# Cross-attention and ternary FFN on one core: the first context in rows and turned on TensorE, the last batch's projection and scores in three passes over 12-bit parts

## The chip, the cores and the metric

The kernel runs on one core of a Trainium2 chip, in one launch. The metric is the device time of an execution in microseconds (us). The kernel before was run three times on the chip, and one more execution was recorded by the hardware profiler.

## What is computed

Four batches of 512 rows. `x` is 512 wide, the context 256 wide; the projections give 128 columns; the FFN has 2048 hidden columns.

```python
query = ctx @ Wq.T + bq                       # per batch, 512 x 128
key   = ctx @ Wk.T + bk
attention = softmax(query @ key.T, axis=-1)   # 512 x 512
x = x + layernorm(x) @ attention.T            # "bln,bmn->blm"
w1q, w2q = ternary(w1), ternary(w2)           # clip(round(w / mean|w|), -1, 1)
h = gelu(layernorm(x) @ w1q.T + b1)
x = x + h @ w2q.T + b2
```

The softmax is sharp and its arguments are large, so that query, key and scores are wanted at float32's accuracy. That is why the kernel computes them with float32 matmuls and all else with float16 operands, split in a high and a low part where accuracy asks for it.

## The kernel before

Every engine has a program of its own, written out by hand in the order in which it is to run; semaphores are the only link between them. Nothing is scheduled by a tool: an instruction waits for its semaphores, and all behind it on its engine waits too.

**The head.** SyncE's queue (SP) loads the context of batch 0 as four quarters (`load_ctx`, L243) of 256-byte pieces, laid out so that VectorE (DVE) can turn 32x32 blocks: `turn_ctx` (L760) gives `ctxT`, the context with its 256 columns on partitions. After that come x of batch 0, the two biases bq and bk (L308, L309), context and x of batch 1, the 8 MB of weights, and the rest. ScalarE's queue (ACT) loads Wq and Wk and b1. TensorE (PE) runs ten filler matmuls (`warm_up`, L426), turns Wq and Wk through the identity (L555), turns b1's 16 rows (L559), runs four more fillers, and waits for `WT_done` and `ctxT_ready`. `project(0)` (L430) is four float32 matmuls of 128 x 512, two for the query (s=0) and two for the key (s=1). ACT adds the biases while it copies to `qkT` (`copy_qk`, L641), and `scores(0)` (L439) is four float32 matmuls of 128 x 512. Then `project(1)`, the transposes of xn and probs of batch 0 on PE (`turn_xn` L446, `turn_probs` L457), `scores(1)`, `turn_xn(1)`, `attend(0)` (L475, 12 float16 matmuls for each of four tiles), `turn_probs(1)`, `attend(1)`, `project(2)` and `scores(2)`.

**b1 and the weights' scales.** `b1_columns` (DVE, L858) copies the turned b1 and sums its absolute values, `total(B1)` (PE, L470) adds over partitions by a matmul with ones, and `scale_gelu` (DVE, L868) makes the scale of the hidden values out of it. For w1 and w2 ACT sums absolute values by chunks (`sum_abs`, L691), DVE adds the chunks (`abs_rows`, L847), PE totals, DVE makes the scale (`quantiser_scale`, L851), GpSimd (POOL) scales and rounds each chunk (`round_weights`, L389), DVE clips (`quantise`, L880), and SP turns the result by DMA.

**The body.** `hidden(b, g)` (L499) is 32 float16 matmuls, four groups a batch; `first_output` (L515) and `output(b, t)` (L530) 32 float16 matmuls per tile. In the stage of batch 1, `attend(2)` lies between the hidden groups. After `hidden(1, 3)` comes `project(3)`, then `output(1, 0)`, scores of tiles 0 and 1, `output(1, 1)`, scores of tiles 2 and 3, `output(1, 2)`, `output(1, 3)`. The context of batch 3 was turned long before, on DVE (L993). POOL normalises x for attention (`layernorm`, L352) and for the FFN (`layernorm2`, L363), divides the probabilities (`normalise_probs`, L376) and adds b2 (`add_b2`, L382).

Two waits matter below. `attend(0)` waits for `exp_done` of batch 1, since it writes the bank that held those scores:

```python
attend(0, lambda t: pe.wait_ge(exp_done, NT + t + 1), [0, 1])
```

and `scores(1)` waits for `xn0_read`, which DVE's `low_turned_xn(0)` raises after `moments(1)`:

```python
moments(1)
low_turned_xn(0)
low_turned_probs(0)
maximum(1, 0)
```

Of the kernel before, what the change touches and what calls it, by code (L numbers as in the profile page):

```python
# [9 lines left out]
F16 = mybir.dt.float16  # L10
U8 = mybir.dt.uint8
# [10 lines left out]
WARM_UP_2 = 4  # L22
ROUND = 1.5 * 2.0 ** 23


def xattn_ffn(nc, x, ctx_in, Wq, bq, Wk, bk, w1, b1, w2, b2, out):
# [20 lines left out]
    with ExitStack() as stack:  # L47
# [18 lines left out]
        ctx_sb = sb("ctx_sb", [P, L // R, C // Q])  # L66
        ctxT = sb("ctxT", [P, NC, L])
        qkT = sb("qkT", [P, 2, L])
        WT = sb("WT", [P, 2, NC, H])
        abs_out = sb("abs_out", [P, CH], U8)  # L70
# [65 lines left out]

        def turned_half(b, n):
            return turned[min(b, EARLY)][:, n * ST:(n + 1) * ST].rearrange("p (v j t) -> p v j t", v=2, j=ND)
# [11 lines left out]
        W_here, b1_here, bqk_here, ctx_here = sem("W_here"), sem("b1_here"), sem("bqk_here"), sem("ctx_here")  # L150
        x_here = [sem(f"x_here{b}") for b in range(B)]
# [11 lines left out]
        rstd2_done, x2n_done = sem("rstd2_done"), sem("x2n_done")  # L163
        scaled, rounded = sem("scaled"), sem("rounded")
# [3 lines left out]
        WT_ready, b1T_ready, total_ready = sem("WT_ready"), sem("b1T_ready"), sem("total_ready")  # L168
        qk_ready, scores_ready = sem("qk_ready"), sem("scores_ready")
# [12 lines left out]
        xn0_read = sem("xn0_read")  # L182
        ctxT_ready, b1_col_done, b1_abs_done = sem("ctxT_ready"), sem("b1_col_done"), sem("b1_abs_done")
        stats_done, mv_done = sem("stats_done"), sem("mv_done")
        stats2_done, mv2_done = sem("stats2_done"), sem("mv2_done")
        max_done, inv_done, x2_done, y_done = sem("max_done"), sem("inv_done"), sem("x2_done"), sem("y_done")
        abs_row_done, total_read, inv_scale_done = sem("abs_row_done"), sem("total_read"), sem("inv_scale_done")
# [16 lines left out]
        def qk_bank(b, s):  # L204
            return ps_t[s] if b in (1, EARLY) else ps_e[s]
# [36 lines left out]
        def _(sp):  # L242
            def load_ctx(b):  # L243
                if b:
                    sp.wait_ge(ctxT_ready, b)
                for q in range(Q):
                    sp.dma_start(ctx_sb[q * R:(q + 1) * R], ctx_view[b, q]).then_inc(ctx_here, 16)  # L247
# [97 lines left out]
        def _(pool):  # L345
# [52 lines left out]

            nc.gpsimd.memset(ident[:], 0.0).then_inc(ident_zero, 1)
# [16 lines left out]
            add_b2(1)  # L416
            layernorm2(2)
            layernorm(3)
# [6 lines left out]
        def _(pe):  # L425
            def warm_up(times):  # L426
                for _ in range(times):
                    nc.tensor.matmul(ps_e[0][:], gT_lo[:, 0, 0:P], gT_lo[:, 0], start=True, stop=True)
# [9 lines left out]

            def scores(b, tiles, free):  # L439
                pe.wait_ge(qkT_done, 2 * b + 2)  # L440
# [16 lines left out]
            def turn_probs(b):  # L457
                pe.wait_ge(probs_done, NT * b + NT)
                for j in range(NT):
                    if b:  # L460
                        pe.wait_ge(bank_read[j], N_PROBS1)
                    elif j < 2:
                        pe.wait_ge(qkT_done, 2 + j + 1)
                    elif j == 3:
                        pe.wait_ge(total_read, B1 + 1)
# [33 lines left out]
            def hidden(b, g):  # L499
                if g == 0:  # L500
                    pe.wait_ge(x2T_here[b], 32 if b else 64)
                for t in range(4):
                    if b == 0 and t % 2 == 0:
                        pe.wait_ge(w1T_here[2 * g + t // 2], 16)
                    if b == 0 and g == 0 and t == 3:
                        pe.wait_ge(total_read, W2 + 1)
# [42 lines left out]
            warm_up(WARM_UP)  # L549
# [8 lines left out]
            pe.wait_ge(b1_here, 16)  # L558
            nc.tensor.transpose(ps_e[3][:, 0:NF], b1_rows[:], ident[0:NF, 0:NF]).then_inc(b1T_ready, 1)  # L559
            warm_up(WARM_UP_2)  # L560
            pe.wait_ge(WT_done, 1)
            project(0, lambda s: None)

            total(B1, ps_t[3])
# [516 lines left out]
```

## Time and profile before

| | |
|---|---|
| three runs, us | 313.17, 311.74, 312.80 (median 312.8) |
| the profiled execution, us | 312.49 |
| its span, first to last instruction, us | 310.7 |
| PE busy | 303.9 us, 98% of the span, 1401 matmul records |
| PE weight loads (beside the matmuls) | 144.2 us, 46% |
| DVE busy | 153.7 us, 49% |
| ACT busy | 143.9 us, 46% |
| POOL busy | 109.2 us, 35% |
| DMA | 32.24 MB, mean 104 GB/s |

Line numbers (L435) are those of the kernel before. A record is one instruction on the chip; a float32 matmul of the program leaves two matmul records, a float16 one leaves one. "Idle before" in a row is how long that engine had stood still, with what released it. The chain is the sequence of work that ended last, followed back from the last instruction. SPq and ACTq are the sequencers that issue DMAs; the time in such a row is that of the issue, and the landing is told apart.

### The profile page before, as it was taken

What the parts mean: (1) busy time and instruction counts of PE and PEld (TensorE: products, weight loads), DVE (VectorE), ACT (ScalarE), POOL (GpSimd) and SP (SyncE); (2) the same over time, 40 slices, a digit from 0 to 9 for tenths busy, and PEclk for the clock granted to TensorE, in tenths of its full rate; (3) what the DMA queues carried; (4) which work ended last, traced back from release to release, by engine and by line L of the source; (5) the groups of instructions that cost most, each with busy time, mean ns of one, the idle gap of its engine ahead of it and who ended that gap; (6) DMA issues with size and microseconds to landing.
All of it is one profiled execution on the core that took longest, in us unless ns stands there. A gap on an engine that the chain in (4) does not pass through costs nothing.

```text
span 310.7 us, 3674 instructions
## 1 busy us (share of the span) xinstructions
PE 303.9 (98%) x1401; PEld 144.2 (46%) x1401; DVE 153.7 (49%) x295; ACT 143.9 (46%) x253; POOL 109.2 (35%) x111
## 2 busy tenths in 40 slices
PE   6799999999999999999999999999999999999996
PEld 3366544444444444444444444444444444444455
DVE  0888896764598853755308342445433003442101
ACT  2179998577723506542654604545440017762000
POOL 0276339999979960000903620000650000000000
PEclk9999999999999999999999999999999999999999
DMA  7899999674653992000032854000034100000011
GB/s 174 237 381 408 361 277 205 131 135 103 121 104 63 155 228 105 2 0 0 0 70 54 166 103 154 0 0 0 2 69 115 56 34 0 0 2 0 34 49 54
DMA packets 66706, 32.24 MB, mean 104 GB/s; under 512 B 59504, under 2 KB 60032, under 8 KB 66176
## 3 DMA queue, kind: packets, MB, share of 16 engines
q1 hardware_dynamic: 66368, 31.73, 40.4%
q10 hardware_dynamic: 320, 0.27, 0.4%
q8 instruction: 11, 0.18, 0.2%
q14 instruction: 7, 0.06, 0.1%
HBM read 15.21 MB, written 4.19 MB: 62 GB/s over the span
## 4 chain that ended last, share of the span: by engine, by line
PE 96%; DMA 2%; DVE 1%; SPq 0%; ACT 0%; issue 0%
PE ps_t L511 36%; PE ps_e L536 24%; PE ps_e L494 13%; PE ps_e L525 9%; PE ps_e L443 5%; PE ps_e L435 2%; PE ps_e L543 2%; PE ps_t L435 2%; DMA ctx_sb<-in_ctx 2%; PE ps_t L467 1%; PE ps_e L454 1%; PE ps_t L454 1%; SPq L247 0%; DVE ctxT L764 0%; ACT qkT L644 0%; DVE x_sb L1055 0%
## 5 line engine op out<-in xcount | busy, mean ns | idle before, releaser
L511 PE MATMUL ps_t<-x2T,w1T 128*128 128x512 f16 x512 | 112.1, 379 | 0.0
L706 ACT ACTIVATE ps_t<-ps_t,b_col 128x512 f32<-128x512 f32 x64 | 42.5, 665 | 96.6 <-PE ps_t L511 96.6
L511 PEld LDWEIGHTS ps_t<-x2T,w1T 128*128 128x128 f16 x512 | 50.1, 98 | 60.7 <-issue 0.6
L900 DVE SCALAR_TENSOR_TENSOR gT_lo<-ps_t,h_scale,gT_hi 128x512 f16<-128x512 f32 x64 | 45.1, 746 | 66.2 <-ACT gT_hi L711 66.2
L536 PE MATMUL ps_e<-w_raw,gT_hi 128*128 128x512 f16 x176 | 66.7, 379 | 0.0
L536 PE MATMUL ps_e<-w_raw,gT_lo 128*128 128x512 f16 x176 | 66.7, 379 | 0.0
L349 POOL TENSOR_TENSOR rstd<-var_eps,minus_half 128x4 f32<-128x4 f32 (+1 forms) x9 | 8.5, 947 | 99.7 <-DVE neg_mean L813 99.7
L711 ACT ACTIVATE gT_hi<-ps_t,h_scale 128x512 f16<-128x512 f32 x64 | 40.3, 684 | 0.0
L906 DVE SCALAR_TENSOR_TENSOR x_sb<-ps_e,h_unscale,x_sb 128x512 f32<-128x512 f32 x15 | 11.0, 748 | 57.9 <-PE ps_e L536 54.6
L536 PEld LDWEIGHTS ps_e<-w_raw,gT_lo 128*128 128x128 f16 x176 | 17.2, 98 | 21.4 <-issue 1.0
L536 PEld LDWEIGHTS ps_e<-w_raw,gT_hi 128*128 128x128 f16 x176 | 17.2, 98 | 21.1 <-issue 0.7
L525 PE MATMUL ps_e<-w_raw,gT_hi 128*128 128x512 f16 x64 | 24.3, 379 | 0.0
L525 PE MATMUL ps_e<-w_raw,gT_lo 128*128 128x512 f16 x64 | 24.3, 379 | 0.0
L494 PE MATMUL ps_e<-w_raw 128*128 128x512 f16 x96 | 21.7, 379 | 0.0
L387 POOL TENSOR_TENSOR x_sb<-x_sb,b_sb 128x512 f32<-128x512 f32 x16 | 21.0, 1343 | 0.0
L379 POOL TENSOR_SCALAR probs<-probs,row_inv 128x512 f32<-128x512 f32 x16 | 14.7, 935 | 17.3 <-DVE row_inv L809 17.3
L393 POOL TENSOR_SCALAR w_raw<-w_raw,inv_scale 128x1024 f32<-128x1024 f32 x16 | 20.8, 1301 | 0.0
L650 ACT ACTIVATE probs<-ps_e,row_max 128x512 f32<-128x512 f32 x16 | 10.9, 686 | 15.0 <-DVE row_max L804 14.7
L396 POOL TENSOR_SCALAR w_raw<-w_raw 128x1024 f16<-128x1024 f32 x16 | 17.2, 1074 | 1.4
L698 ACT ACTIVATE abs_out<-w_raw 128x1024 uint8<-128x1024 f32 x16 | 17.1, 1066 | 0.4
L443 PE MATMUL ps_e<-qkT 128*128 128x512 f32 x32 | 14.7, 598 | 0.7 <-ACT qkT L644 0.7
L494 PEld LDWEIGHTS ps_e<-w_raw 128*128 128x128 f16 x96 | 9.4, 98 | 11.3
(86 smaller groups left out, 290.9 us busy)
## 6 DMA issues: line engine op xcount, KB each, us to landing
w_raw<-in_L_ffn_w SPq DMA_DIRECT2D x8, 1024.0 KB, 14.7
x_sb<-in_x SPq DMA_DIRECT2D x4, 1024.0 KB, 7.5
out<-x_sb SPq DMA_DIRECT2D x15, 256.0 KB, 2.6
ctx_sb<-in_ctx SPq DMA_DIRECT2D x16, 128.0 KB, 3.2
b_sb<-in_L_ffn_b SPq DMA_DIRECT2D x1, 256.0 KB, 7.2
w_raw<-w_raw SPq DMA_TRANSPOSE x16, 3.8
out<-x_sb SPq DMA_DIRECT2D x2, 128.0 KB, 1.7
x2n<-in_L_xattn_Wq ACTq DMA_DIRECT2D x1, 128.0 KB, 3.0
```

What stands on the lines that cost most here:

```text
L387: nc.gpsimd.tensor_tensor(x_sb[:, b, t], x_sb[:, b, t], b2_sb[:], ALU.add).then_inc(b2_added, 1)
L393: nc.gpsimd.tensor_scalar(src, src, inv_scale[:, m:m + 1], ROUND, ALU.mult, ALU.add).then_inc(scaled, 1)
L396: nc.gpsimd.tensor_scalar(chunk_whole(m, c), src, -ROUND, 1.0, ALU.add, ALU.mult).then_inc(rounded, 1)
L443: nc.tensor.matmul(scores_bank(b, t)[:], qkT[:, 0, t * P:(t + 1) * P], qkT[:, 1], start=True, stop=True).then_inc(scores_ready, 1)
L494: mm = nc.tensor.matmul(attn_bank(b, t)[:], xnT(b)[:, u, j, t * P:(t + 1) * P], probsT(b)[:, v, j], start=(n == 0 and j == 0), stop=(n == ...
L511: mm = nc.tensor.matmul(ps_t[t][:], w1T[:, k, j], x2T[:, b % 2, v, :, j], start=(v == 0 and j == 0), stop=(v == 1 and j == ND - 1))
L525: mm = nc.tensor.matmul(y_bank(0, t)[:], part[:, k, t * P:(t + 1) * P], w2T[:, k], start=(k == 0 and part is gT_hi), stop=(k == NF - 1 and ...
L536: mm = nc.tensor.matmul(y_bank(b, t)[:], part[:, k, t * P:(t + 1) * P], w2T[:, k], start=(k == 0 and part is gT_hi), stop=(k == NF - 1 and ...
L698: nc.scalar.activation(abs_out[:], flat[:, c * CH:(c + 1) * CH], ACT.Abs, accum_out=abs_sum[:, m, c:c + 1]).then_inc(abs_done, 1)
L706: nc.scalar.activation(ps_t[t][:], ps_t[t][:], ACT.Gelu, scale=1.0 / LN_SCALE, bias=b1_col[:, k:k + 1]).then_inc(gelu_done, 1)
L711: nc.scalar.activation(gT_hi[:, k], ps_t[t][:], ACT.Identity, scale=h_scale[:, 0:1]).then_inc(gT_hi_done, 1)
L900: nc.vector.scalar_tensor_tensor(out=gT_lo[:, k], in0=ps_t[t][:], scalar=h_scale[:, 0:1], in1=gT_hi[:, k], op0=ALU.mult, op1=ALU.subtract) ...
```

## The change

1. The context of batch 0 comes in rows of 1 KB, in two DMAs, each with its own semaphore; PE turns it (8 transposes through the identity into ps_t0 and ps_t1), and DVE copies it to `ctxT` in two halves. The projection of batch 0 (`first_projection`) takes half k=0 for key and query first, then half k=1, into ps_t2 and ps_t3.
2. ACT copies the key of batch 0 first, then 128 columns of the query, then the other 384 (`copy_first_qk`); the first tile of scores waits for the first two only.
3. bq and bk are loaded on ACT's queue, between Wk and b1, no longer on SP's behind x.
4. The four later fillers on PE are gone. b1 is turned after `project(1)`; `b1_columns` comes before `moments(1)` on DVE. `total(B1)` comes after the first tile of `attend(1)`, with `total(W1)` right behind it (before: `total(W1)` ahead of that tile). `scale_gelu` and `abs_rows(W1)` move back on DVE; `quantiser_scale(W1)` comes after `low_x2(0, (0, 1))`.
5. For the last batch, Wq and Wk, the context and the projected query and key are each cut in two parts: the upper 12 bits of the mantissa's word (`& -(1 << 12)`) and the rest, of type float32r. DVE cuts (`cut_W`, `cut_ctx`, `split_qk`), POOL writes the upper part and, for W and the context, the lower one by subtraction. The projection and the scores are then sums of three products, upper by upper, upper by lower, lower by upper: 12 and 12 matmuls of 128 x 512 with float32r operands for 4 and 4 of float32.
6. `kernel()` builds with `dynamic_dma_scratch_size=4096`.

```diff
@@ sync
+            def load_ctx0():
+                rows = ctx_in[0].rearrange("(t p) c -> p t c", p=P)
+                for h in range(2):
+                    sp.dma_start(ctx0_rows[:, 2 * h:2 * h + 2], rows[:, 2 * h:2 * h + 2]).then_inc(ctx0_here[h], 16)
...
-            load_ctx(0)
+            load_ctx0()
             load_x(0)
-            sp.dma_start(bqk[:, 0:1], bq.rearrange("(p a) -> p a", a=1)).then_inc(bqk_here, 16)
-            sp.dma_start(bqk[:, 1:2], bk.rearrange("(p a) -> p a", a=1)).then_inc(bqk_here, 16)
             load_ctx(1)
@@ gpsimd
+            def split_W():
+                pool.wait_ge(W_cut_done, 1)
+                flat = W_parts[:].rearrange("p v s k h -> p v (s k h)")
+                nc.gpsimd.tensor_scalar(flat[:, 0], W_cut, 1.0, None, ALU.mult).then_inc(W_parts_done, 1)
+                nc.gpsimd.tensor_tensor(flat[:, 1], WT[:].rearrange("p s k h -> p (s k h)"), W_cut,
+                                        ALU.subtract).then_inc(W_parts_done, 1)
...
             add_b2(1)
+            split_W()
+            split_ctx()
             layernorm2(2)
+            upper_qk()
             layernorm(3)
@@ tensor
+            def first_projection():
+
+                for h in range(2):
+                    pe.wait_ge(ctx0_here[h], 16)
+                    for k in range(NC):
+                        for t in (2 * h, 2 * h + 1):
+                            mm = nc.tensor.transpose(ps_t[k][:, t * P:(t + 1) * P], ctx0_columns[:, t, k], ident[:])
+                        if h == 1:
+                            mm.then_inc(ctx0T_ready, 1)
+                pe.wait_ge(WT_done, 1)
+                pe.wait_ge(ctx0T_done, 1)
+                for s in (1, 0):
+                    nc.tensor.matmul(qk_bank(0, s)[:], WT[:, s, 0], ctxT[:, 0], start=True, stop=False)
+                pe.wait_ge(ctxT_ready, 1)
+                for s in (1, 0):
+                    nc.tensor.matmul(qk_bank(0, s)[:], WT[:, s, 1], ctxT[:, 1], start=False,
+                                     stop=True).then_inc(qk_ready, 1)
...
+            PARTS = ((0, 0), (0, 1), (1, 0))
+
+            def project_by_parts(free):
+                pe.wait_ge(W_parts_done, 2)
+                pe.wait_ge(ctx_parts_done, 2)
+                for s in range(2):
+                    free(s)
+                    for n, (u, v) in enumerate(PARTS):
+                        for k in range(NC):
+                            mm = nc.tensor.matmul(qk_bank(LAST, s)[:], W_parts[:, u, s, k], ctx_parts[:, v, k],
+                                                  start=(n == 0 and k == 0), stop=(n == 2 and k == NC - 1))
+                    mm.then_inc(qk_ready, 1)
+
+            def scores_by_parts(tiles, free):
+                pe.wait_ge(qk_upper_done, 1)
+                pe.wait_ge(qk_lower_done, 1)
+                for t in tiles:
+                    free(t)
+                    for n, (u, v) in enumerate(PARTS):
+                        mm = nc.tensor.matmul(scores_bank(LAST, t)[:], qk_parts[:, u, 0, t * P:(t + 1) * P],
+                                              qk_parts[:, v, 1], start=(n == 0), stop=(n == 2))
+                    mm.then_inc(scores_ready, 1)
...
+            attend(1, lambda t: pe.wait_ge(x2_done, t + 1), [0])
+            pe.wait_ge(bank_read[2], N_PROBS1 + 1)
+            total(B1, ps_t[2])
             pe.wait_ge(bank_read[3], N_PROBS1 + 1)
             total(W1, ps_t[3])
-            attend(1, lambda t: pe.wait_ge(x2_done, t + 1), range(3))
+            attend(1, lambda t: pe.wait_ge(x2_done, t + 1), [1, 2])
@@ scalar
+            act.dma_start(bqk[:, 0:1], bq.rearrange("(p a) -> p a", a=1)).then_inc(bqk_here, 16)
+            act.dma_start(bqk[:, 1:2], bk.rearrange("(p a) -> p a", a=1)).then_inc(bqk_here, 16)
             act.dma_start(b1_rows[:], b1_view).then_inc(b1_here, 16)
@@ vector
+            def cut(out_t, in_t, done):
+                nc.vector.tensor_scalar(out_t.bitcast(I32), in_t.bitcast(I32), UPPER_BITS, None,
+                                        ALU.bitwise_and).then_inc(done, 1)
...
+            def split_qk():
+                dve.wait_ge(qkT_done, 2 * B + 1)
+                dve.wait_ge(ctx_parts_done, 2)
+                flat = qkT[:].rearrange("p s l -> p (s l)")
+                cut(qk_cut, flat, qk_cut_done)
+                dve.wait_ge(qk_cut_done, 1)
+                nc.vector.tensor_tensor(qk_parts[:, 1].rearrange("p s l -> p (s l)"), flat, qk_cut,
+                                        ALU.subtract).then_inc(qk_lower_done, 1)
```

`split_ctx` and `upper_qk` on POOL are written as `split_W` is, over 128 x 1024 values; `cut_ctx` on DVE waits for `W_parts_done`, since both cuts use the same buffer.

How the order changes at three places. First PE's program from its start, where `ps_t<-ctxT,WT` is a projection, `ps_e<-qkT` the scores, and x4 counts matmuls of the program. Before:

```order
L428 MATMUL ps_e<-gT_lo 128x512 x10
L555 MATMUL ps_e<-ident,x2n 128x128 x4
L559 MATMUL ps_e<-ident,ones 128x16
L428 MATMUL ps_e<-gT_lo 128x512 x4
L435 MATMUL ps_e<-ctxT,WT 128x512 x4
L473 MATMUL ps_t<-abs_row,ones 128x1
L443 MATMUL ps_e<-qkT 128x512 x4
L435 MATMUL ps_t<-ctxT,WT 128x512 x4
L454 MATMUL ps_e<-ident,xn 128x128 x16
```

Now:

```order
L634 MATMUL ps_e<-gT_lo 128x512 x10
L640 MATMUL ps_e<-ident,x2n 128x128 x4
L477 MATMUL ps_t<-ident,ctx_sb 128x128 x8
L483 MATMUL ps_t<-ctxT,WT 128x512 x2
L486 MATMUL ps_t<-ctxT,WT 128x512 x2
L525 MATMUL ps_e<-qkT 128x512 x4
L494 MATMUL ps_t<-ctxT,WT 128x512 x4
L651 MATMUL ps_t<-ident,ones 128x16
L536 MATMUL ps_e<-ident,xn 128x128 x16
```

Eight transposes of the context came in, b1's transpose (`ident,ones`) moved behind the projection of batch 1, and four fillers and the total of b1 left this stretch.

Second, DVE over the same stretch, before (`b_col` and `b_abs` are `b1_columns`, `stats<-x_sb` is `moments`):

```order
L764 STREAM_TRANSPOSE ctxT<-ctx_sb 128x16x2x32
L860 COPY b_col<-ps_e 128x16
L861 MEMSET ones 128x128
L863 TENSOR_SCALAR b_abs<-b_col 128x16
L866 TENSOR_REDUCE abs_row<-b_abs 128x1
L818 BN_STATS stats<-x_sb 128x6 x4
```

Now, the context's two copies at the start, and the stretch from the first inverses to the moments of batch 1:

```order
L856 COPY ctxT<-ps_t 128x512 x2
L936 BN_STATS stats<-x_sb 128x6 x4
...
L927 RECIPROCAL row_inv<-row_sum 128x1 x3
L978 COPY b_col<-ps_t 128x16
L979 MEMSET ones 128x128
L981 TENSOR_SCALAR b_abs<-b_col 128x16
L984 TENSOR_REDUCE abs_row<-b_abs 128x1
L936 BN_STATS stats<-x_sb 128x6 x4
L939 BN_AGGR mv<-stats 128x2 x4
```

The four instructions on b1 moved from ahead of the moments of batch 0 to ahead of those of batch 1, and their input now comes from a PE instruction behind `project(1)`.

Third, POOL between the b2 sum of batch 1 and the layernorm of batch 3, now:

```order
L410 TENSOR_TENSOR x_sb<-x_sb,b_sb 128x512 x4
L425 TENSOR_SCALAR W_parts<-ctx_sb 128x512
L426 TENSOR_TENSOR W_parts<-WT,ctx_sb 128x512
L432 TENSOR_SCALAR parts<-ctx_sb 128x1024
L433 TENSOR_TENSOR parts<-ctxT,ctx_sb 128x1024
L372 TENSOR_TENSOR rstd<-var_eps,minus_half 128x4
L396 TENSOR_SCALAR x2n<-x_sb,neg_mean,rstd 128x512 x4
L438 TENSOR_SCALAR parts<-ctx_sb 128x1024
L372 TENSOR_TENSOR rstd<-var_eps,minus_half 128x4
```

Before, the `x_sb<-x_sb,b_sb` row was followed at once by `rstd`, `x2n` and the next `rstd`; the five rows that write `W_parts` and `parts` are new.

## Rows read from the trace of the kernel before

**Rows 1.** Page, parts 1 and 2: engines' busy time, and granted clock by slices.

```profile
PE 303.9 (98%) x1401; PEld 144.2 (46%) x1401; DVE 153.7 (49%) x295; ACT 143.9 (46%) x253; POOL 109.2 (35%) x111
...
PEclk9999999999999999999999999999999999999999
```

**Rows 2.** The chain that ended last, in order: start us, us, what.

```profile
9.28 3.69 PE ps_e L435 x8
...
13.73 3.70 PE ps_e L443 x8
...
20.86 1.75 PE ps_e L454 x16
...
55.67 0.12 PE ps_t L473 x2
...
59.32 27.63 PE ps_t L511 x128
...
152.56 3.43 PE ps_e L435 x8
...
162.90 1.72 PE ps_e L443 x4
```

**Rows 3.** Timeline of the head: start us, us, engine, line, operation [idle before].

```profile
1.17 4.21 PE L428 MATMUL ps_e<-gT_lo 128*128 128x512 f16 x10 [1.17 <-DVE gT_lo L910]
...
5.22 0.63 PE L555 MATMUL ps_e<-ident,x2n 128*128 128x128 f32 x4
...
7.24 1.04 PE L428 MATMUL ps_e<-gT_lo 128*128 128x512 f16 x4
7.88 1.25 DVE L764 STREAM_TRANSPOSE ctxT<-ctx_sb 128x1024 f32<-128x1024 f32 x1 [6.76 <-DMA ctx_sb<-in_ctx]
9.05 0.14 DVE L860 COPY b_col<-ps_e 128x16 f32<-128x16 f32 x1
...
9.43 0.17 DVE L866 TENSOR_REDUCE abs_row<-b_abs 128x1 f32<-128x16 f32 x1
...
10.49 2.47 DVE L818 BATCH_NORM_STATS2 stats<-x_sb 128x6 f32<-128x512 f32 x4 [0.89 <-DMA x_sb<-in_x]
...
12.99 0.69 ACT L644 ACTIVATE qkT<-ps_e,bqk 128x512 f32<-128x512 f32 x1 [0.96 <-PE ps_e L435]
```

**Rows 4.** DMA issues of the head: KB each, us from issue to landing.

```profile
bqk<-in_L_xattn_bk SPq DMA_DIRECT2D x1, 0.5 KB, 6.9
```

**Rows 5.** Timeline of DVE and of ACT's exponentials, 19 to 28 us.

```profile
19.08 2.45 DVE L818 BATCH_NORM_STATS2 stats<-x_sb 128x6 f32<-128x512 f32 x4
...
26.89 1.87 DVE L804 TENSOR_REDUCE row_max<-ps_e 128x1 f32<-128x512 f32 x3
...
27.61 0.68 ACT L650 ACTIVATE probs<-ps_e,row_max 128x512 f32<-128x512 f32 x1
```

**Rows 6.** Timeline of DVE, 41 to 44 us.

```profile
41.68 0.69 DVE L829 SCALAR_TENSOR_TENSOR x_sb<-ps_e,x_sb 128x512 f32<-128x512 f32 x1 [0.33 <-PE ps_e L494]
...
43.43 0.16 DVE L813 TENSOR_SCALAR neg_mean<-mv 128x2 f32<-128x2 f32 x1
```

**Rows 7.** SP's issues by time, then an issue's landing (us after it) in a window.

```profile
51.36 2.69 SPq L271 DMA_TRANSPOSE x2T<-gT_lo  x2
...
x2T<-gT_lo SPq DMA_TRANSPOSE x1, 3.3
```

**Rows 8.** Timeline of POOL, ACT and DVE around the last projection, 107 to 163 us.

```profile
107.87 5.80 POOL L387 TENSOR_TENSOR x_sb<-x_sb,b_sb 128x512 f32<-128x512 f32 x4
147.82 1.02 POOL L349 TENSOR_TENSOR rstd<-var_eps,minus_half 128x4 f32<-128x4 f32 x1 [34.14 <-DVE neg_mean L813]
...
156.03 0.69 ACT L644 ACTIVATE qkT<-ps_e,bqk 128x512 f32<-128x512 f32 x1 [1.01 <-PE ps_e L435]
...
162.94 0.75 DVE L906 SCALAR_TENSOR_TENSOR x_sb<-ps_e,h_unscale,x_sb 128x512 f32<-128x512 f32 x1 [7.63 <-PE ps_e L536]
```

**Rows 9.** Page, part 5: POOL's work on 128 x 1024 values.

```profile
L393 POOL TENSOR_SCALAR w_raw<-w_raw,inv_scale 128x1024 f32<-128x1024 f32 x16 | 20.8, 1301 | 0.0
```

More of the change, by code:

```diff
@@ L10 @@
 F16 = mybir.dt.float16
+F32R = mybir.dt.float32r
 U8 = mybir.dt.uint8
@@ L69, in xattn_ffn @@
         WT = sb("WT", [P, 2, NC, H])
+        W_parts = sb("W_parts", [P, 2, 2, NC, H], F32R)
+        parts = sb("parts", [P, 2, NC * L], F32R)
         abs_out = sb("abs_out", [P, CH], U8)
@@ L204, in qk_bank @@
         def qk_bank(b, s):
-            return ps_t[s] if b in (1, EARLY) else ps_e[s]
+            if b == 0:
+                return ps_t[2 + s]
+            return ps_t[s] if b <= EARLY else ps_e[s]
         def scores_bank(b, t):
@@ L548, in _ @@
             pe.wait_ge(zeros_done, 1)
-            warm_up(WARM_UP)
+            for _ in range(WARM_UP):
+                nc.tensor.matmul(ps_e[0][:], gT_lo[:, 0, 0:P], gT_lo[:, 0], start=True, stop=True)
             pe.wait_ge(ident_done, 1)
@@ L557, in _ @@
             mm.then_inc(WT_ready, 1)
[L558 to L564, printed above, removed]
+            first_projection()
             def free(t):
-                if t == 3:
-                    pe.wait_ge(b1_col_done, 1)
+                if t == 1:
+                    pe.wait_ge(qkT_done, 3)
             scores(0, range(NT), free)
             project(1, lambda k: None)
+            pe.wait_ge(b1_here, 16)
+            nc.tensor.transpose(ps_t[2][:, 0:NF], b1_rows[:], ident[0:NF, 0:NF]).then_inc(b1T_ready, 1)
             turn_xn(0)
@@ L640, in _, with copy_first_qk @@
         def _(act):
+            def copy_first_qk():
+                for s, columns, n in ((1, slice(0, L), 1), (0, slice(0, P), 2), (0, slice(P, L), 2)):
+                    act.wait_ge(qk_ready, n)
+                    nc.scalar.activation(qkT[:, s, columns], qk_bank(0, s)[:, columns], ACT.Identity,
+                                         bias=bqk[:, s:s + 1]).then_inc(qkT_done, 1)
             def copy_qk(b):
@@ L759, in _, with copy_turned_ctx0 @@
         def _(dve):
+            def copy_turned_ctx0():
+                for k, done in enumerate((ctx0T_done, ctxT_ready)):
+                    dve.wait_ge(ctx0T_ready, k + 1)
+                    nc.vector.tensor_copy(ctxT[:, k], ps_t[k][:]).then_inc(done, 1)
             def turn_ctx(b):
-                dve.wait_ge(ctx_here, 16 * Q * (b + 1))
-                if b:
-                    dve.wait_ge(qk_ready, 2 * b)
+                dve.wait_ge(ctx_here, 16 * Q * b)
+                dve.wait_ge(qk_ready, 2 * b)
                 nc.vector.transpose(ctxT[:].rearrange("p k (tb r) -> p tb k r", r=R),
@@ L923, in _ @@
                 inverse(0, t)
+            b1_columns()
             moments(1)
@@ L942, in _ @@
             moments2(0, 2)
-            abs_rows(W1)
             residual(0, 3)
@@ L946, in _ @@
             aggregate2(0, (2, 3))
+            abs_rows(W1)
+            low_x2(0, (0, 1))
             quantiser_scale(W1, ps_t[3])
-            low_x2(0, (0, 1))
             turn_ctx(2)
```

77 lines of the change are left out of this document (53 added, 24 removed).

## The prediction

> **What bounds the kernel now.** The page's first part comes first: PE is busy for 303.9 of 310.7 us, no other engine for half of it [rows 1]. Then the chain of waits: from 9.28 us on it holds almost nothing but PE, and after 13.73 nothing else up to the last instruction [rows 2]. So each microsecond taken out of PE's own work counts in full, wherever it stands, and one saved elsewhere counts only in the first 14 us, where the chain runs through the context's DMA (DVE got it at 7.88), the transpose on DVE, the projection and one copy on ACT [rows 2, 3]. Third, the timeline: when PE comes earlier, which engine is the next to be late? That is DVE, from 19 to 29 us [rows 5].
>
> **Pace of PE.** A float16 matmul of 128 x 512 costs 27.63 / 128 = 0.216 us; a float32 one 3.43 / 4 = 0.858 us, in two records of 0.429 [rows 2]. A float32 transpose of 128 x 128 costs 1.75 / 16 = 0.109 us.
>
> **The last batch.** The projection (3.43 us at 152.56) and the scores (two stretches of 1.72, the first at 162.90) are 6.87 us of PE [rows 2]. In their place come 24 matmuls with float32r operands, a type that this trace does not hold. Lower bound: the float16 pace, 24 x 0.216 = 5.18 us, a gain of 1.69. Upper bounds: one float32 record each, 24 x 0.429 = 10.3 us, a loss of 3.43; or a whole float32 matmul each, 20.6 us, a loss of 13.7. They break even at 6.87 / 24 = 0.286 us. I take 0.216, because of what is computed: a float32 matmul costs four float16 passes, as products of two halves by two halves would, and the new code forms three of these products itself, from operands that are already cut. That is one pass each. The Trainium skill says the same in "FP8 and Floating Point Precision", section TensorE Precision Notes: true FP32 takes four passes through the array, and FP32 at reduced precision is read as four bytes and cut to 22 bits; by its count one float32r pass would be a quarter of 0.858, and the term a gain of 1.7. No row here shows such a pass.
>
> What makes the parts is off PE. POOL: on W a copy and a subtraction of 512 columns, on the context and on query and key 1024 columns each. A product with a constant over 1024 costs 1.30 us [rows 9], an addition of two tensors over 512 1.45 [rows 8], so about 0.65 + 1.45 + 1.3 + 2.9 = 6.3 us, and upper_qk 1.3. POOL stands idle for 34.14 us from 113.7 to 147.8 [rows 8], so the first 6.3 are covered. DVE cuts W (about 0.7) and the context (1.4) in gaps around 97 and 116 us; the context's cut waits until POOL has finished W, about 2.1 us after 113.7, which is when DVE comes to it. Query and key are the tight one. ACT's second copy ends at 156.7 [rows 8], now about 1.7 earlier; then DVE's cut (up to 1.4), subtraction (up to 2.9 beside POOL) and POOL's copy (1.3): ready by 160 at the latest. Scores start one output tile (32 x 0.216 = 6.91) after the projection, at 152.56 + 2.59 + 6.91 = 162.1 before any gain in the head is taken off, and both sides move together. DVE was idle for 7.63 us before 162.94 [rows 8]. I cost this at nothing; were the cover gone, PE would stand still before tile 0 of the scores, by however much the parts are late. POOL's layernorm of batch 3 starts some 6 us later than before, still far ahead of its reader, ACT, which comes to it after the exponentials at about 166.
>
> **The head.** Before, the scores of batch 0 start at 13.73 [rows 2]. Now: PE has turned W by 5.85 [rows 3]; the context, the same 512 KB in 1 KB pieces, I expect between 5.0 and 6.5 us (in 256-byte pieces it was there at 7.88 [rows 3]). Eight transposes at 0.109 take until about 6.6. DVE's copy of half k=0, at the price of a pass over 128 x 512 (1.87 / 3 = 0.62 [rows 5], with latency 0.7), lasts until 7.3; the second half is ready at 8.0, before PE wants it. The projection (3.69 with its tail) ends at 10.95. ACT has the key by then and copies 128 columns of the query: between 0.2 and the 0.69 of a full copy [rows 3], I take 0.3. Scores start at about 11.3, 2.4 us earlier. bq and bk must be there at 9.9: bk landed 6.9 us after its issue behind the x of batch 0 [rows 4]; on ACT's queue it is issued at about 2.2, so by 9.1 even at that price.
>
> **How much of the 2.4 stays.** PE then does scores(0) and project(1), 3.43 each, to 18.2, and now b1's transpose (0.1 and its tail), to 18.4. DVE waits for exactly that: with moments(0) no longer late (x of batch 0 landed at 10.49 [rows 3], now earlier), DVE is through with batch 0's maxima at about 17.3 and stands idle until 18.45. b1_columns takes 0.6 (its last instruction started 0.38 after its first and ran 0.17 [rows 3]). So moments(1) starts at about 19.1, where it started before, 19.08 [rows 5]. Everything behind it on DVE is where it was: `low_turned_xn(0)` from 22.1, the maxima of batch 1 at 26.9, the first exponential of batch 1 done at 28.3 [rows 5]. PE arrives at scores(1) at 21.9 and waits for `xn0_read` about 0.8 us, then a little for xn of batch 1, and at attend(0) for `exp_done` until 28.35. Before, attend(0) began at 20.86 + 3 x 1.75 (transposes) + 3.43 (scores(1)) = 29.54 [rows 2], so 1.2 us are left.
>
> The next loss is at the totals. PE reaches them after attend(0), turn_probs(1) and the first tile of attend(1): 28.35 + 5.18 + 1.75 + 5.18 + 2.59 = 43.05. `abs_rows(W1)` now stands behind `aggregate2`, which ended at 43.59 [rows 6]; DVE had waited 0.33 us for PE ahead of that stretch and did `abs_rows` in 0.14 inside it, so it can be at most 0.47 earlier: 43.1, and `abs_rows` done at 43.3. PE goes on at 43.5, and comes to the end of the third tile of attend(1) at 48.7 against 49.64. That leaves 0.9. The total of w2 waits for ACT's last sum of absolute values, which the change does not make earlier; PE came there at 55.67 without a wait [rows 2] and comes now at 54.8. I put the loss at nothing; at most it is the 0.9. hidden(0) needs x2T: its last two DMAs were issued between 51.36 and 54.05 and landed 3.3 after issue [rows 7], so by 57.4 at the latest, and hidden(0) began at 59.32 [rows 2]. That leaves 1.9 us to spare, and the 0.9 goes on to the end.
>
> **Sum.** -0.9 - 1.7 = -2.6 us on the profiled execution's 312.49: **309.9 us**. That execution lies 0.3 below the median of 312.8; against the median the change is 2.9 us, or 0.9%, of which 0.3 is only that offset. A measurement of this kernel can tell a difference of about 0.5%, 1.6 us.
>
> **Rivals.**
> - *The head's gain gets through whole* (-2.4 in place of -0.9). For it: every wait listed is under 1 us, and DVE may be faster than I put it. Against: b1_columns waits for PE, and all of DVE with it. 312.49 - 2.4 - 1.7 = 308.4.
> - *The head's gain is lost or reversed.* Each tenth by which the scores of batch 0 start after 11.3 goes through PE's b1 transpose into DVE's chain, and back into attend(0) in full. If the context lands at 7.9 as before, they start at about 12.9; DVE is then 1.6 late, attend(0) starts at 29.9, 0.4 later than before: 312.49 + 0.4 - 1.7 = 311.2, and 310.8 where the two just cancel.
> - *Float32r passes run at half pace or less.* Place: the 24 matmuls from 152 us on. It decides from 0.286 us each. With 0.429 the result is 312.49 - 0.9 + 3.4 = 315.0, slower. For it: the only four-byte operands here cost 0.429 a record, and their transposes 0.109 for 128 columns, twice the float16 pace per column; a loss of 3.4 needs no more than that to be so. Against: a transpose loads new weights for only 128 columns, which may set its pace.
> - *The clock.* The ten fillers ran 4.21 us for ten, 0.42 each, the four later ones 1.04 for four, 0.26 with the tail [rows 3], though the page shows the granted clock at 9 tenths or more in every slice [rows 1]: by the pace, the clock went from 1.2 to 2.4 GHz between them. The change takes those four out, and until 7.3 PE has only short transposes. If the clock falls back, the projection and the scores of batch 0 cost up to twice 3.43 each, and what DVE waits for comes late: +3.4 to +6.9 on the head, less the 2.4: 311.8 to 315.3. The Trainium skill, "TensorE: Matmul & The Clock Gate", section The HAM clock gate, has the clock go back to 1.2 GHz when the engine has been idle for long enough, and in section PE-mode transpose that transposes do not count as activity; by those rules the stretch from 5.4 to 7.3 is idle, and the time would be 311.8 or more if that were long enough. For now the trace speaks against it: before, PE had only b1's transpose between 5.85 and 7.24, stood still again from 8.28 to 9.28, and the projection ran at full pace.
>
> **Chances.** Forecast, between 309.2 and 310.6: 0.52. Head gain whole, around 308.4: 0.12. Head gain lost or nearly, 310.7 to 311.7: 0.20. Float32r slow, 315 or more: 0.11. Clock, 311.8 to 315.3: 0.05. The likeliest gives 309.9. From 308.3 to 312.0 only the slow float32r and most of the clock case are left out, and a little at either side. Faster by over 0.5% means under 311.2: 0.52 + 0.12 + 0.12 of the lost cases = 0.76. Within 0.5%: 0.08 + 0.02 of the clock = 0.10. Slower, over 314.4: 0.11 and 0.03 = 0.14.
>
> **What would show it.** In the chain: projection of batch 3 at about 2.6 us and scores in two stretches of 1.3, with 24 records of 0.216 spacing; a projection over 3.43 makes that term wrong. In the head: scores(0) at 11 to 11.6 us; DVE waiting for PE ahead of the copy to `b_col`, and moments(1) at 19 to 19.3; PE waiting on DVE before scores(1), on ACT before attend(0), and on DVE before the total of w1; hidden(0) from 58.2 to 58.7. A PE that waits before the first scores of batch 3 would show the parts late. If PE waits nowhere between 18 and 45 us, my account of the head is wrong even if the time is right.

## The result, and the profile after

The changed kernel took 310.99 us in the median of 20 runs (310.48 to 311.51), the kernel before 312.19 in 20 runs, the three known ones among them (311.07 to 314.19): ratio 0.9964, 95% interval 0.9952 to 0.9975. That is 1.2 us, or 0.36%, faster. The forecast was 309.9 and a change of 2.9 us against the median of the three runs then known, 312.8. The time lies in the range from 308.3 to 312.0; the change of 1.2 us is within what I had called "no change", 0.5%. Of the 1.7 us between the two changes, 0.6 is that the kernel before is better described by 312.2 than by 312.8. The other 1.1 us is the kernel's.

One thing beside the medians: of the 71 runs with a granted clock on record in which the head is the old one (the kernel before and experiment 1), 8 took 312.8 to 314.9 us with a mean granted clock of 0.995 of full speed, and none of the 95 runs with the changed head did. No trace of such a run was kept, so where they lose their time, and which part of the new head ends it, stays open.

The profiled execution of the change took 311.50 us, with a span of 309.7; before it was 312.49 and 310.7. So the two traces differ by 1.0 us. The page, part 1:

```profile
PE 304.0 (98%) x1413; PEld 146.6 (47%) x1413; DVE 159.1 (51%) x300; ACT 143.5 (46%) x254; POOL 120.9 (39%) x116
```

PE has 12 records more and is still busy for 98% [rows 1]. The chain that ended last, start us, us, what:

```profile
1.17 4.45 PE ps_e L634 x10
5.62 0.85 PE ps_e L640 x4
6.47 0.91 PE ps_t L477 x6
...
7.41 0.70 DVE ctxT L856
8.11 0.14 issue
8.24 1.96 PE ps_t L483 x4
10.20 1.73 PE ps_t L486 x4
...
11.95 0.38 ACT qkT L729
...
12.37 3.70 PE ps_e L525 x8
16.07 3.43 PE ps_t L494 x8
19.51 0.17 PE ps_t L651
...
19.71 0.17 DVE b_col L978
...
20.30 2.38 DVE stats L936 x4
...
23.30 0.60 DVE w1T L873
...
24.04 3.67 PE ps_e L525 x8
27.71 1.85 PE ps_t L536 x16
29.56 5.33 PE ps_e L576 x24
...
44.41 0.36 PE ps_t L555 x4
...
59.65 27.63 PE ps_t L595 x128
...
152.89 2.73 PE ps_e L507 x12
...
162.54 1.38 PE ps_e L517 x6
...
170.85 1.39 PE ps_e L517 x6
```

Two things are to be seen. First, from 12.37 on PE is no longer alone on the chain, as it was from 13.73 before [rows 2]: at 19.7 the chain leaves PE for DVE, over b1's copy and the moments of batch 1, and comes back at 24.0. The scores of batch 0 start 1.36 us earlier (12.37 for 13.73), but hidden(0) starts at 59.65 for 59.32, 0.33 later. Second, the projection of batch 3 takes 2.73 us for 3.43, the two stretches of scores 1.38 and 1.39 for 1.72 each. The sum is 0.33 - 0.70 - 0.67 = -1.04 us, and the spans differ by 1.0. So in this pair of traces the whole gain comes from the parts, and the head gives a little back.

Two rows of DVE's and two of POOL's timeline show the making of the parts (fp32r is float32r):

```profile
117.27 0.69 DVE L900 TENSOR_SCALAR ctx_sb<-ctxT 128x1024 int32<-128x1024 int32 x1 [0.90 <-POOL W_parts L426]
...
157.11 1.23 DVE L917 TENSOR_TENSOR parts<-qkT,ctx_sb 128x1024 fp32r<-128x1024 f32 x1
120.79 2.34 POOL L433 TENSOR_TENSOR parts<-ctxT,ctx_sb 128x1024 fp32r<-128x1024 f32 x1
...
157.16 3.81 POOL L438 TENSOR_SCALAR parts<-ctx_sb 128x1024 fp32r<-128x1024 f32 x1 [4.84 <-DVE ctx_sb L900]
```

The last of them, upper_qk beside DVE's subtraction, took 3.81 us where I had put 1.3, and was done at 160.97, 1.6 us before PE wanted it at 162.54. It stayed covered, with less room than I thought. The mask `& -(1 << 12)` clears the lowest 12 of the 32 bits, so that the upper part keeps sign, exponent and the 11 highest bits of the mantissa: "the upper 12 bits" in the account of the change is to be read so, with the leading one counted.

### The profile page after: what moved, and what is told of

The parts are those of the page before. It is cut to its first block, busy times and chain, and to the rows that moved or that the text cites. A ratio compares the mean times of both kernels' runs of the same rounds, so it can differ in the third digit from the quotient of the medians.

```text
span 309.7 us, 3709 instructions
## 1 busy us (share of the span) xinstructions
PE 304.0 (98%) x1413; PEld 146.6 (47%) x1413; DVE 159.1 (51%) x300; ACT 143.5 (46%) x254; POOL 120.9 (39%) x116
## 4 chain that ended last, share of the span: by engine, by line
PE 97%; DVE 2%; issue 0%; ACT 0%; DVEq 0%
PE ps_t L595 36%; PE ps_e L620 25%; PE ps_e L576 13%; PE ps_e L609 9%; PE ps_e L525 4%; PE ps_e L627 2%; PE ps_t L494 2%; PE ps_e L634 1%; PE ps_e L517 1%; PE ps_e L507 1%; DVE stats L936 1%; PE ps_t L483 1%; PE ps_t L536 1%; PE ps_t L549 1%; PE ps_t L486 1%; PE ps_t L477 0%
## 5 line engine op out<-in xcount | busy, mean ns | idle before, releaser
L383 POOL TENSOR_SCALAR xn<-x_sb,neg_mean,rstd 128x512 f32<-128x512 f32 x16 | 14.7, 932 | 0.4
L576 PEld LDWEIGHTS ps_e<-w_raw 128*128 128x128 f16 x96 | 9.4, 98 | 11.3
```

The costliest lines, as they stand in the source:

```text
L383: nc.gpsimd.tensor_scalar(xn[:, t], x_sb[:, b, t], neg_mean[:, t:t + 1], rstd[:, t:t + 1], ALU.add, ALU.mult).then_inc(xn_done, 1)
L576: mm = nc.tensor.matmul(attn_bank(b, t)[:], xnT(b)[:, u, j, t * P:(t + 1) * P], probsT(b)[:, v, j], start=(n == 0 and j == 0), stop=(n == ...
```

## The experiments

My theory after the result: the parts are worth 1.35 to 1.4 us and cost nothing elsewhere; the head is worth nothing, because DVE's `b1_columns` waits for a transpose that PE does behind `project(1)`, and `moments(1)` and all of DVE wait with it. The rivals: a head gain that this execution did not show, or one that is lost further down (ACT's sums, the weights' DMA, the totals). All ratios below are to the kernel before on the same chip.

**1. The parts alone.** The kernel before, with items 5 and 6 of the change and nothing of items 1 to 4. The diff shows the two places on PE; what makes the parts comes with them.

```diff
 # in the kernel before
-                    project(3, lambda s: pe.wait_ge(x2_done, NT * 2 + s + 3))
+                    project_by_parts(lambda s: pe.wait_ge(x2_done, NT * 2 + s + 3))
...
-                    scores(3, (0, 1), scores_free(3))
+                    scores_by_parts((0, 1), scores_free(3))
...
```

> The kernel before with the 12-bit parts of the last batch alone; the head is as it was. Theory (the gain of the change is all from the parts, since a float32r matmul of 128 x 512 is spaced by 0.2275 us): projection of batch 3 2.73 us, scores 2 x 1.38, 1.35 us faster than before, so 310.8 against 312.2 in the median. Rival (the parts gave 1.7 and the rest was lost in the stages around them): 1.7 faster and some wait elsewhere. Rival (the parts gave nothing, the head gave it): the same as before within 0.3 us.

310.68 us against 312.09, ratio 0.9956 (0.993 to 0.9983): 1.41 us faster. From its chain:

```profile
58.88 27.63 PE ps_t L568 x128
...
152.12 2.77 PE ps_e L482 x12
...
161.81 1.38 PE ps_e L492 x6
```

The term is as read from the trace of the changed kernel, and nothing on this chain waits for the parts. The interval of these runs, 0.5 to 2.2 us, would hold a gain of 1.7 as well; the chain does not, with 2.77, 1.38 and 1.39 for 6.87 us before.

**2. The head alone.** The changed kernel without the parts: `project(3)` and `scores(3)` in float32, the POOL and DVE work on the parts left out.

```diff
-                    project_by_parts(lambda s: pe.wait_ge(x2_done, NT * 2 + s + 3))
+                    project(3, lambda s: pe.wait_ge(x2_done, NT * 2 + s + 3))
...
-            split_W()
-            split_ctx()
...
```

> The changed kernel with the last batch's projection and scores back in float32 and nothing of the parts made. Theory (the earlier scores of batch 0 are given back, because DVE waits for b1's transpose behind project(1)): within 0.4 us of before, 312.0 to 312.5. Rival (the head gains its 0.9 in most executions and the profiled one was unlucky): 0.7 to 1.0 faster. Rival (the head costs more, the parts gain more): 0.5 or more slower.

312.17 against 312.09, ratio 0.9992 (0.9971 to 1.0013): no gain that these runs can tell, as the theory said; the forecast 0.9 us lies at the very edge of the interval. Item 6 is in this kernel too. The chain shows the same detour:

```profile
11.83 3.70 PE ps_e L522 x8
...
19.16 0.17 DVE b_col L975
```

**3. DVE does not wait for b1.** `b1_columns` behind `moments(1)`.

```diff
-            b1_columns()
             moments(1)
+            b1_columns()
```

> The changed kernel with b1_columns behind moments(1) on DVE, so that the moments do not wait for PE. Theory (that wait passes the head's delay to the whole DVE chain): moments(1) starts at about 18.3 in place of 20.3 us, low_turned_xn(0) at 21.9 in place of 23.2, attend(0) about 1.2 earlier; 1.0 to 1.2 us faster than the changed kernel, about 309.9. Rival (ACT's sums of absolute values or the weights' DMA hold the next stage anyway): under 0.3 us. Rival (x of batch 1 is not there before 20 us): nothing.

309.78 us, ratio 0.9918 (0.9887 to 0.9948), 2.3 us faster than before, where the changed kernel was 1.2 faster: some 1.1 us more. The chain is PE without a break from the scores of batch 0 on:

```profile
11.37 3.70 PE ps_e L525 x8
...
27.49 5.18 PE ps_e L576 x24
...
57.40 27.63 PE ps_t L595 x128
```

This profile began with an early head (11.37), but the stretch behind it is shorter too: 46.03 us from the scores of batch 0 to hidden(0), for 47.28 in the changed kernel. ACT's sums and the weights did not hold it back here.

**4. Columns or weights.** Each of the 12 score matmuls cut in two of 256 columns. One execution, the profiled one (310.90 us), is all there is of it; it is read for the spacing of the matmuls alone.

```diff
-                    for n, (u, v) in enumerate(PARTS):
-                        mm = nc.tensor.matmul(scores_bank(LAST, t)[:], qk_parts[:, u, 0, t * P:(t + 1) * P],
-                                              qk_parts[:, v, 1], start=(n == 0), stop=(n == 2))
+                    for c in (slice(0, L // 2), slice(L // 2, L)):
+                        for n, (u, v) in enumerate(PARTS):
+                            mm = nc.tensor.matmul(scores_bank(LAST, t)[:, c], qk_parts[:, u, 0, t * P:(t + 1) * P],
+                                                  qk_parts[:, v, 1, c], start=(n == 0), stop=(n == 2))
```

> The changed kernel with each of the 12 score matmuls cut in two of 256 columns, each with its own load of weights: 24 matmuls. If the spacing of 0.2275 us is set by the load of four-byte weights (0.188 a record), it stays at 0.2275 for half the columns, and each stretch of scores takes 2.7 us. If it is set by the columns (and something fixed), the spacing is 0.11 to 0.13 and a stretch takes 1.4 to 1.5 us.

The chain of waits of this run (start us, length us, engine, tile, line, count):

```profile
161.90 1.42 PE ps_e L518 x12
```

Its groups of instructions (busy us, mean ns of one | idle us before them):

```profile
L518 PEld LDWEIGHTS ps_e<-parts 128*128 128x128 f32 x24 | 3.1, 190 | 0.3
```

Twelve of 256 columns take 1.42 us, 0.118 each, six of 512 took 1.38, 0.230 each. The spacing goes with the columns; a weight load that is shown as 190 ns long does not hold a stream of matmuls spaced by 118. Against float16 at the same width (64 in 7.00 us at the end of the chain, 0.109 each; 0.216 at 512 columns) a float32r matmul costs about 0.01 us more, at either width.

**5. b1 in idle time.** b1 turned into ps_e3 while PE waits for ACT's first query columns, `b1_columns` while DVE waits for the context of batch 1. The last tile of scores, which writes ps_e3, waits until DVE has copied b1.

```diff
             first_projection()
+            pe.wait_ge(b1_here, 16)
+            nc.tensor.transpose(ps_e[3][:, 0:NF], b1_rows[:], ident[0:NF, 0:NF]).then_inc(b1T_ready, 1)
...
             moments(0)
+            b1_columns()
             turn_ctx(1)
...
-            b1_columns()
             moments(1)
```

> The changed kernel with b1 turned into ps_e3 where PE waits for ACT's copy of the first query (0.4 us of idle time), and b1_columns between moments(0) and turn_ctx(1) on DVE, where DVE waits 1.3 us for the context of batch 1. Theory (b1's transpose behind project(1) costs its DVE wait, 1.2 us, and 0.3 of PE's own time): 1.5 us faster than the changed kernel, 309.5, and 0.3 faster than with b1_columns behind the moments. Rival (b1 itself, issued last on ACT's queue, lands at 9.2 or later and holds PE): the scores of batch 0 start later, 310 or more. Rival (DVE's wait was only part of it): as with b1_columns behind the moments, 309.8.

309.49 us, ratio 0.9926 (0.9908 to 0.9945). From its chain:

```profile
12.43 3.70 PE ps_e L525 x8
16.13 3.43 PE ps_t L494 x8
19.56 1.75 PE ps_e L536 x16
...
58.16 27.63 PE ps_t L595 x128
```

Even with a late head (12.43) hidden(0) starts at 58.16. The stretch between is 45.73 us, 0.30 less than in experiment 3: b1's transpose is off the path.

**6 and 7. Fillers.** Experiment 3 with `WARM_UP = 6` and with `WARM_UP = 14`.

> The version with b1_columns behind the moments, with 6 fillers in place of 10. There PE works without a stop from the scores of batch 0 on, so that what the head gains or loses reaches the end. Theory (PE turns W and the context at the end of the fillers, W is there at 4.9 us, and TensorE's clock rises from 1.2 GHz at 4 to 7 us whatever stands there): within 0.4 us, either way. Rival (the fillers hold the clock up and without them the first projection runs at 1.2 GHz): the scores of batch 0 start 1 to 3 us later, 311 to 313.

> The same with 14 fillers. Theory: the four cost 0.22 to 0.43 each ahead of the transposes, less what the faster transposes give back: 0.5 to 1.2 us slower, 310.3 to 311. Rival (the missing clock is what the head lacks, and more fillers bring it earlier): as fast or faster, with less spread from run to run.

Six: 310.31 us in 4 runs, ratio 0.9943 (0.9924 to 0.9962). Fourteen: 310.50 in 5 runs, ratio 0.9955 (0.9938 to 0.9971). Against 309.78 for ten, measured on another chip, six are 0.5 slower, just more than I expected, and fourteen 0.7 slower, as expected. The nearest kernel with ten on the same chip, experiment 8, took 310.04 in 4 runs. All these intervals overlap, so neither is shown to be slower; what is shown is that neither is faster. First six, then fourteen:

```profile
4.80 1.10 PE ps_e L640 x4
5.90 1.29 PE ps_t L477 x6
```

```profile
1.17 5.44 PE ps_e L634 x14
6.61 0.47 PE ps_e L640 x4
7.08 0.73 PE ps_t L477 x6
```

With six, PE waits for Wk until 4.80 and then turns everything at the slower of PE's two paces: 0.21 us a transpose, 1.29 for six. With fourteen, the transposes run at the faster one, 0.109 each (0.73 for six with the tail), but start a microsecond later. Ten lie between, and what their transposes cost depends on the execution. The profile of fourteen was its slowest but one at 311.07, and not for the fillers alone: its chain also runs over the context of batch 1,

```profile
10.60 3.91 DMA ctx_sb<-in_ctx
```

which landed at 14.5 and held DVE.

**8. The biases back on SP's queue,** in experiment 3.

```diff
             load_x(0)
+            sp.dma_start(bqk[:, 0:1], bq.rearrange("(p a) -> p a", a=1)).then_inc(bqk_here, 16)
+            sp.dma_start(bqk[:, 1:2], bk.rearrange("(p a) -> p a", a=1)).then_inc(bqk_here, 16)
             load_ctx(1)
```

> The version with b1_columns behind the moments, with bq and bk back on SP's queue behind the x of batch 0. They are wanted at about 9.9 us by ACT. If their landing behind x still costs 6.4 to 6.9 us from an issue at 2.3 and 2.8, they are there at 9.7 at the latest: no difference beyond 0.2 us, and that part of the change is worth nothing. If x of batch 0 pushes them to 10.5 or more, the scores of batch 0 start by that much later: 0.5 to 1 us slower, and that part was needed.

310.04 us in 4 runs, ratio 0.9933 (0.9915 to 0.9952), within 0.3 of 309.78. Its scores of batch 0 start at 12.10, inside the spread of the others. The issues, KB each and us to landing:

```profile
ones<-in_L_ffn_b ACTq DMA_DIRECT2D x1, 8.0 KB, 4.2
bqk<-in_L_xattn_bq SPq DMA_DIRECT2D x1, 0.5 KB, 6.1
bqk<-in_L_xattn_bk SPq DMA_DIRECT2D x1, 0.5 KB, 5.9
```

They land 6 us after issue behind x, the last at 8.7, before ACT wants them. On ACT's queue bq took 4.5 and bk 6.7 in the changed kernel, and b1 behind them 6.6, where without them on its queue it took 4.2 here and 5.3 in the kernel before. Moving the biases was worth nothing that four runs can tell.

**9 to 12, on one chip.** The changed kernel again; experiment 5 again; experiment 5 without the parts; and the changed kernel with b1 turned ahead of `project(1)`:

```diff
+            pe.wait_ge(b1_here, 16)
+            nc.tensor.transpose(ps_t[2][:, 0:NF], b1_rows[:], ident[0:NF, 0:NF]).then_inc(b1T_ready, 1)
             project(1, lambda k: None)
-            pe.wait_ge(b1_here, 16)
-            nc.tensor.transpose(ps_t[2][:, 0:NF], b1_rows[:], ident[0:NF, 0:NF]).then_inc(b1T_ready, 1)
```

> The changed kernel again, on one chip with the next three. 1.1 to 1.3 us faster than before; the scores of batch 0 start between 11.4 and 12.5 us, by when TensorE's clock has risen, and attend(0) follows them by about 17.2 us.

> The version with b1 turned in PE's gap ahead of the scores of batch 0, again. Theory: 1.4 to 1.5 us faster than the changed kernel on the same chip, 2.5 to 2.7 faster than before. If the first measurement was luck with the clock: under 1.1.

> The same head without the 12-bit parts (projection and scores of the last batch in float32). Theory (parts and head add up, and the head is worth what the DVE wait took): 1.37 us slower than with the parts, 1.1 to 1.3 faster than before, where the head of the changed kernel alone gave nothing. Rival (the head's gain needs the time that the parts free): no faster than 0.5.

> The changed kernel with b1 turned on PE ahead of project(1) in place of behind it, b1_columns still ahead of moments(1) on DVE: the order on DVE is unchanged, only what it waits for is earlier. Theory (the wait for PE is the cost, not the four small instructions): DVE does not wait, moments(1) starts at 18.6 to 19.0 us; 1.0 to 1.3 us faster than the changed kernel. Rival (the 0.6 us of b1's instructions on DVE ahead of the moments is what delays all): 0.3 or less.

| kernel | median us | runs | ratio to before (312.33) | 95% interval |
|---|---|---|---|---|
| changed kernel | 311.11 | 12 | 0.9960 | 0.9941 to 0.9979 |
| b1 in idle time | 309.53 | 6 | 0.9907 | 0.9875 to 0.9938 |
| the same, no parts | 310.56 | 12 | 0.9941 | 0.9920 to 0.9962 |
| b1 turned ahead of project(1) | 310.03 | 7 | 0.9922 | 0.9892 to 0.9951 |

b1 in idle time is 1.58 us faster than the changed kernel (expected 1.4 to 1.5), and no run of either falls into the range of the other (309.11 to 310.13, 310.38 to 311.58). Without the parts it is still 1.77 faster than before, where the changed head gave nothing; I had expected 1.1 to 1.3. The parts are then worth 1.03 us here, where I had expected 1.37; at 12 and 6 runs that is within the noise, and no run settles it. With b1 turned early, DVE runs the same instructions in the same order and only finds its input there: 1.08 of the 1.58 us come back. From that kernel's DVE timeline:

```profile
17.93 2.46 DVE L936 BATCH_NORM_STATS2 stats<-x_sb 128x6 f32<-128x512 f32 x4
```

The moments of batch 1 start at 17.93 for 20.21 in the profile after. Part of that is an earlier head; counted from the scores of batch 0, they start 6.13 us later for 7.84. So the wait is what costs, and the four small instructions are not.

The profiled execution of the third kernel, its slowest of 12 at 311.74, shows the next wait. From its DVE timeline:

```profile
14.41 1.25 DVE L860 STREAM_TRANSPOSE ctxT<-ctx_sb 128x1024 f32<-128x1024 f32 x1 [1.65 <-DMA ctx_sb<-in_ctx]
...
19.17 2.46 DVE L935 BATCH_NORM_STATS2 stats<-x_sb 128x6 f32<-128x512 f32 x4
```

The context of batch 1 came late: DVE stood 1.65 us for it, 0.36 in the profile of b1 in idle time, again. DVE carried that on as it had carried b1, and the moments of batch 1 start 6.85 us after the scores of batch 0, for 5.59 there.

## Why the prediction was wrong

The table reads every profile in the same way: when the scores of batch 0 start, when hidden(0) starts, and the stretch between. (Where the chain does not pass through the scores of batch 0, their start is from PE's timeline.)

| profile | scores(0) us | hidden(0) us | between |
|---|---|---|---|
| before | 13.73 | 59.32 | 45.59 |
| parts alone | 12.97 | 58.88 | 45.91 |
| changed kernel | 12.37 | 59.65 | 47.28 |
| changed kernel, again | 11.54 | 58.82 | 47.28 |
| head alone | 11.83 | 59.10 | 47.27 |
| scores in halves | 11.73 | 59.00 | 47.27 |
| b1 behind the moments | 11.37 | 57.40 | 46.03 |
| b1 turned ahead of project(1) | 11.80 | 57.89 | 46.09 |
| b1 in idle time | 12.43 | 58.16 | 45.73 |
| b1 in idle time, again | 12.25 | 57.98 | 45.73 |
| the same, no parts | 12.32 | 58.61 | 46.29 |
| b1 behind the moments, biases on SP | 12.10 | 58.14 | 46.04 |
| b1 behind the moments, 6 fillers | 12.29 | 58.46 | 46.17 |
| b1 behind the moments, 14 fillers | 12.80 | 59.23 | 46.43 |

**The head's start: wrong, and the main step that failed.** I put the scores of batch 0 at 11.3; they began at 12.37 in the profile, and between 11.37 and 12.43 in the nine others with this head and ten fillers. The prediction had "PE has turned W by 5.85", taken from the trace before, and "Eight transposes at 0.109 take until about 6.6". PE was done with W at 6.47 and with the context at 7.4. In the trace before, the pace had risen by the time W was turned (0.63 for four); in the profile after, four took 0.85 on the chain and the first ones of the context were slow too. DVE's copy then ended at 8.11 where I had 7.3, and the projection at 11.93 where I had 10.95. I took one execution's pace for a property of the kernel, at the one place where it varies.

Not all of the 1.07 us is that. The second profile of the changed kernel had W turned at 5.82, as I had assumed, and every transpose of the context at the fast pace:

```profile
5.82 0.73 PE ps_t L477 x6
6.57 0.70 DVE ctxT L856
...
7.41 1.96 PE ps_t L483 x4
...
11.12 0.38 ACT qkT L729
11.54 3.70 PE ps_e L525 x8
```

Its scores start at 11.54, still 0.24 after my 11.3. That part is handovers that I had left out (0.14 from DVE's copy to PE) and ACT's copy, 0.38 where I took 0.3. The other 0.83 of the profile's 1.07 is the slow pace: 0.36 in the fillers (4.45 for 4.09), 0.29 in W (0.85 for 0.56), 0.18 in the context (0.91 for 0.73). The profiled execution also lies 0.5 above the median. By the same sum the median execution starts its scores at about 11.9, an estimate from 310.99: the forecast time was missed by 1.1 us, of which about 0.6 is the start, 0.3 the parts and 0.2 the stretch between.

**What passes through: right.** From 11.3 to my hidden(0) at 58.4 were 47.1 us; measured were 47.27 and 47.28 in the four profiles of kernels with the detour, 1.69 more than before. The mechanism was the one described: DVE stands for b1's transpose (idle 1.45 us in the profile), the moments of batch 1 come late, PE waits for DVE ahead of scores(1):

```profile
24.04 3.67 PE L525 MATMUL ps_e<-qkT 128*128 128x512 f32 x8 [0.73 <-DVE w1T L873]
```

The two further waits that I had named, before attend(0) and before the total of w1, do not show as waits. What is lost there, about 0.6 us, lies in stretches that are each a little longer than before: 3.67 for 3.44 (scores(1)), 1.85 for 1.75 (the transposes), 5.33 for 5.18 (the first half of attend(0)), and 0.15 around the totals. I had counted scores(0) at 3.43 where it took 3.70, as before, which makes most of the missing 0.2. So the lateness of the start counted in full: 1.07 us on the profile. The predicted "each tenth by which the scores of batch 0 start after 11.3" is what happened, and the head's part came to +0.33 in place of -0.9. That was the rival "head's gain is lost or reversed" at 0.20, with 311.2 us for a start at 12.9. Its cause was mainly PE's pace and not the context's landing, which I had named: PE went from W to the context without a wait. The three other profiles with the detour, the changed kernel again, the scores in halves and the head alone, give -0.50, -0.32 and -0.22 for the head, all against the one trace of the kernel before. Over many runs experiment 2 puts it at about nothing.

**The parts: right in kind, too large in size, the second step that failed.** Forecast -1.69 at 0.216 a matmul; measured -1.37 in the chain and -1.41 in experiment 1, at 0.2275 (2.73 / 12). The Trainium skill's count, a quarter of a float32 matmul ("FP8 and Floating Point Precision", TensorE Precision Notes), would be 0.2145, an estimate from the 0.858 here: the trace agrees that it is one pass, and each costs 0.01 us more than that. The rival with float32r at half pace fell.

**What the parts cost elsewhere: nothing, right.** But upper_qk took three times what I gave it (3.81 us in every profile with the parts, for 1.3), and POOL's four instructions on W and the context took 1.50 + 1.27 + 2.77 + 2.34 = 7.9 us for 6.3. Both were covered.

**The clock.** That it falls back without the four fillers did not happen: the projection took 1.96 + 1.73 = 3.69 us, the same as before. What happened is that the pace rose late, while PE was on the short transposes. That this is the clock is read from the pace alone, which changes by a factor of two (a transpose 0.21 and 0.109 us); I take the two as 1.2 and 2.4 GHz. The granted clock of the profile, the 1.00 near the end of this row (then come the DMA share and GB/s), reads full speed all through the head, in the slow stretches too, and so can't confirm it:

```profile
4.00:6.00 2.00, 2.00 (x7) 1.12 (x6) 0.00 (x0) 0.56 (x1) 0.00 (x0) 1.00 0.73 227
```

By the Trainium skill, "TensorE: Matmul & The Clock Gate", section The HAM clock gate, the point of the rise varies from run to run; the traces agree: the ten fillers took between 3.86 and 4.45 us, and where they took 4.45, W's four transposes took 0.46 in one profile and 0.85 in another. I had used that page for the fall and not for the rise.

**The offset.** The base of 312.8 rested on three runs; twenty gave 312.19.

## What to carry to other kernels

When a step is brought forward on the engine that bounds the kernel, list what every other engine now waits for from it, and in which order: an instruction of no importance, placed ahead of important ones on a second engine, hands every delay of its input on to them. Put such side work where both engines stand idle anyway, and check that its input is there. The first microseconds of a trace are one draw of when PE reaches its full pace; what is built on them needs more than one execution.

## What the runs showed of the hardware

- Matmuls with float32r operands of 128 x 512 are spaced by 0.2275 us, float16 ones by 0.216, and float32 ones cost 0.858. At 256 columns it is 0.118 against 0.109. A four-byte weight load shown as 0.190 us does not hold matmuls spaced by 0.118.
- POOL's copy of 128 x 1024 float32 values to float32r took 3.81 us beside a DVE subtraction, and 2.77 at another place (what makes the difference was not tested), for 1.30 from float32 to float32 [rows 9]; DVE's `and` over as many took 0.69.
- A float32 transpose on PE costs 0.21 us at the slow pace and 0.109 at the fast one, so that twelve of them in the head are worth up to 1.2 us (an estimate from the two), by when the pace rises. What decides that moment stayed open; neither six nor fourteen fillers were faster than ten.
- A DMA of 128 four-byte pieces landed 5.9 to 6.9 us after its issue on SP's queue behind x, and on ACT's queue 4.1 to 4.5 (bq) and 6.4 to 7.1 (bk right behind it). The 8 KB of b1 behind the two landed after 6.1 to 6.8 us, for 4.2 to 5.3 where they were on the other queue.

The best version is experiment 5: 309.49 and 309.53 us in two measurements, ratios 0.9926 (0.9908 to 0.9945) and 0.9907 (0.9875 to 0.9938), faster than both kernels.
